# GpSimd's order within a decoder attention step: rotations and addition ahead of the scaling, in place of the scaling first

## The chip, the cores and the metric

The kernel runs on one core of one Trainium2 chip. The metric is device microseconds of one execution; the time of the kernel before is the median of three runs.

## The reference, cut to what matters

The program computes `x + attention branch(layernorm(x)) + decoder(layernorm(x))` for x of 2 x 1024 x 128. The change touches the decoder alone: four layers of causal attention with rotary positions (16 query heads, 4 key heads, width 64) and a mixture of eight experts.

```python
q = q * c + _rot_half(q) * sn
k = k * c + _rot_half(k) * sn
scores = jnp.einsum('bhqd,bhkd->bhqk', q, k) / jnp.sqrt(jnp.asarray(HD, x.dtype))
scores = scores + causal_bias
attn = jax.nn.softmax(scores, axis=-1)
out = jnp.einsum('bhqk,bhkd->bhqd', attn, v)
...
for e in range(E):
    h = jax.nn.silu(x @ wg[e]) * (x @ wu[e])
    out = out + comb[..., e:e + 1] * (h @ wd[e])
```

The softmax is not normalised before the product with the values. The kernel sums the exponentials over the keys (the denominators), and scales the product by their reciprocals afterwards.

## The kernel before, in words

A decoder layer is one block (`layer_block`, L878): attention first, then 32 parts of expert work. Attention goes over 32 pairs of heads with one half of the queries (512) each. A pair whose queries are the first half takes 3 steps, one of the second half 7, so a layer has 160 steps (`STEPS`, L57); a step is one block of 128 keys, the last one of a pair a double. Each engine has its own list of instructions, written out step by step, and waits on semaphores that count.

What the engines do in step s:

- **TensorE (PE)** computes the scores of step s (L1228, L1238), and two steps late the product of the exponentials with the values (L1258). Between them it does "units" that a planner (`schedule`, L195) places by due times: projections of the coming pairs (L745), coarse scores (L765) from which the maxima for the softmax are found, a transposition of these maxima (L812), and the unit "denominators" (L802, L806), which sums over the 128 partitions what has been added up so far. It is placed four steps after the pair's last step (`DEN_LAG`).
- **ScalarE (ACT)** takes the exponential (L1137), rounds the rotated queries (`high`, L538), copies results out of the banks (L646, L684, L1118), and turns denominators into reciprocals in two instructions, logarithm (L659) and exponential of its negative (L661).
- **VectorE (DVE)** adds the exponentials of one head of the pair to the running sum (L923), two steps late; it reduces the coarse scores (L563, L565), multiplies by the cosine (L515) and makes the low parts (L545).
- **GpSimd (POOL)** masks the diagonal blocks (L1045), multiplies by the sine and adds (`sines`: L522, L525, three steps after the projection), adds the exponentials of the other head (L1057, two steps late), and scales the product by the reciprocals (`store`, L1064).
- **SyncE (SP)** issues the transfers: the swap of halves for the rotation (L461) and the maxima's rows (L473).

The scaling of a pair, `store(h)`, waits for the reciprocals of the same step's denominators (`s_recip`) and for ACT's copy of the product (`s_taken`). Who waits for it: ACT's logarithm of the next pair (L658, `s_stored`), three or seven steps later, and PE's output product (L785). Who waits for POOL's addition: PE's denominators (L799), and ACT's exponential five steps on (L1134). Who waits for the rotation: ACT's rounding (L532).

In a layer, 31 of the 32 scalings stand in the step loop; the last stands behind it, at L1092, among the expert work. In 2 of these 31 steps (6 and 83) a rotation stands beside the scaling (two in step 6, one in step 83). In all 31 an addition does: of 384 columns in 15 of them, of 512 in 16.

Of the kernel before, what the change touches and what calls it, by code (L numbers as in the profile page):

```python
# [84 lines left out]
def is_diagonal(s):  # L85
    h, kt = STEPS[s]
    return kt >= 4 * PAIRS[h][1]
# [14 lines left out]
def products(s):  # L102


    q0 = first_query(s)
    if is_double(s):
        return [(0, q0, 0), (1, q0 + P, q0 + P)]
    return [(0, q0, q0)]


def masks_until(s):
    return sum(len(products(k)) for k in range(s + 1) if is_diagonal(k))


def adds_until(s):

    return sum(STEPS[k][1] > 0 for k in range(s + 1))
# [223 lines left out]
MAIN_UNITS = [u for parts in UNITS_AT for units in parts for u in units]  # L341
# [11 lines left out]
def units_at(s, part=None):  # L353

    if not 0 <= s < STEP_COUNT:
        return range(0)
    start = sum(len(units) for parts in UNITS_AT[:s] for units in parts)
    ends = [start]
    for units in UNITS_AT[s]:
        ends.append(ends[-1] + len(units))  # L360
    return range(ends[0], ends[-1]) if part is None else range(ends[part], ends[part + 1])


def ropes_at(s):

    return [LAYER_PLAN.ropes.index(MAIN_UNITS[n]) for n in units_at(s) if MAIN_UNITS[n][0] in ("key", "query")]
# [6 lines left out]
def mixed_of(m, h):  # L373

    return m.mixed[:, h % MIXED, :]
# [142 lines left out]
def sines(pool, m, plan, r):  # L518

    to = m.swapped[r % ROPES][:, :]  # L520
    pool.wait_ge(m.s_swap[r % ROPES], 4 * 16 * (r // ROPES + 1))
    pool.tensor_tensor(to, to, m.sin[:, rope_positions(plan.ropes[r])], ALU.mult).then_inc(m.s_sin, 1)  # L522
    pool.wait_ge(m.s_sin, r + 1)
    pool.wait_ge(m.s_cos, r + 1)
    pool.tensor_tensor(m.rotated[r % ROPES][:, :], m.rotated[r % ROPES][:, :], to, ALU.add).then_inc(m.s_rotated, 1)  # L525
# [352 lines left out]
def layer_block(nc, m, d, layer):  # L878
# [8 lines left out]
    with nc.Block() as block:  # L887
        @block.sync
        def _(sp):

            sp.dma_start(m.wo[:, :, :], d["wo_pairs"][layer]).then_inc(m.s_load_wo, 16)
            sp.dma_start(m.ln2[:, :], d["ln2_w"][layer].rearrange("(c o) -> c o", o=1)).then_inc(m.s_load_moe, 16)
            sp.dma_start(m.wr[:, :], d["wr"][layer]).then_inc(m.s_load_moe, 16)
            for v in range(WRING):
                load_expert(sp, m, d, layer, v)
            transfers(sp, m, plan, MAIN_UNITS)
            if not last:

                sp.wait_ge(m.s_unit, LAST_PROJECTION + 1)
                sp.wait_ge(m.s_hT, 2)  # L900
                load_projections(sp, m, d, layer + 1)
            for v in range(WRING, len(VISITS)):
                if not last:
                    transfers(sp, m, plan, {13: next_units()[0:5], 14: next_units()[5:7], 15: next_units()[7:14]}.get(v, ()))
                sp.wait_ge(m.s_down_unit, FCH * (v - WRING + 1))
                load_expert(sp, m, d, layer, v)
            if not last:
                transfers(sp, m, plan, next_units()[14:])
                for k in range(SHIFTS):
                    sp.wait_ge(m.s_shift[k], 2 * 16 * plan.shifts_until(LAYER_PAIRS + k))  # L910

        @block.vector
        def _(dve):
            def add(s):

                h, kt = STEPS[s]
                dve.wait_ge(m.s_masked if is_diagonal(s) else m.s_probs, masks_until(s) if is_diagonal(s) else s + 1)
                dve.wait_ge(m.s_pv, s - kt + 1)
                _, q0, column = products(s)[0]
                if kt > 1:  # L920
                    dve.wait_ge(m.s_add_v, adds_until(s - 1))
                to = m.prob_sum[h % 3][:, 0, q0:]
                dve.tensor_tensor(to, to, m.probs[s % PROBS][:, 0, column:column + HALF - q0], ALU.add).then_inc(m.s_add_v, 1)  # L923
# [112 lines left out]
        @block.gpsimd  # L1036
        def _(pool):
            def mask(s):

                h, kt = STEPS[s]  # L1040
                pool.wait_ge(m.s_probs, s + 1)
                v = m.probs[s % PROBS] if kt else m.prob_sum[h % 3]
                for _, _, column in products(s):
                    part = v[:, :, column:column + P]
                    pool.affine_select(out=part, in_=part, compare_op=ALU.is_ge, fill=0.0, base=0, pattern=[[0, 2], [1, P]],  # L1045
                                       channel_multiplier=-1).then_inc(m.s_masked, 1)

            def add(s):

                h, kt = STEPS[s]  # L1050
                pool.wait_ge(m.s_masked if is_diagonal(s) else m.s_probs, masks_until(s) if is_diagonal(s) else s + 1)
                pool.wait_ge(m.s_pv, s - kt + 1)
                _, q0, column = products(s)[0]
                if kt > 1:
                    pool.wait_ge(m.s_add_p, adds_until(s - 1))
                to = m.prob_sum[h % 3][:, 1, q0:]
                pool.tensor_tensor(to, to, m.probs[s % PROBS][:, 1, column:column + HALF - q0], ALU.add).then_inc(m.s_add_p, 1)  # L1057

            def store(h):

                pool.wait_ge(m.s_recip, h + 1)
                pool.wait_ge(m.s_taken, h + 1)
                to = mixed_of(m, h)
                pool.tensor_tensor(to, to, m.recip[:, :], ALU.mult).then_inc(m.s_stored, 1)  # L1064

            def split(v):

                b, e = VISITS[v]
                w, slot = v % WRING, v % SPLITS
                pool.wait_ge(m.s_expert[w], 3 * 16 * (v // WRING + 1))  # L1070
                if v >= SPLITS:
                    pool.wait_ge(m.s_up, FCH * (v - SPLITS + 1))
                else:
                    pool.wait_ge(m.s_scores, (START[29], START[30], STEP_COUNT)[v])
                pool.tensor_copy(m.w_hi[slot], m.wgu[:, w, :]).then_inc(m.s_w_hi, 1)
                pool.wait_ge(m.s_w_hi, v + 1)
                pool.tensor_tensor(m.w_lo[slot], m.wgu[:, w, :], m.w_hi[slot].bitcast(F32), ALU.subtract).then_inc(m.s_w_lo, 1)

            for s in range(STEP_COUNT + ADD_LAG):
                if s < STEP_COUNT and is_diagonal(s):  # L1080
                    mask(s)
                for n in units_at(s):
                    if MAIN_UNITS[n][0] == "denominators":
                        store(MAIN_UNITS[n][1])
                for r in ropes_at(s - SIN_LAG):
                    sines(pool, m, plan, r)
                if 0 <= s - ADD_LAG < STEP_COUNT and STEPS[s - ADD_LAG][1] > 0:
                    add(s - ADD_LAG)
                if s == START[30] + 2:
                    split(0)  # L1090
            split(1)
            store(LAYER_PAIRS - 1)  # L1092
            ropes = len(plan.ropes) - 4
            for v in range(2, len(VISITS)):
                split(v)
                if last:
                    continue
                if v == 12:
                    for r in range(ropes, ropes + 2):
                        sines(pool, m, plan, r)  # L1100
                if v == 13:
                    sines(pool, m, plan, ropes + 2)
                if v == 14:
                    sines(pool, m, plan, ropes + 3)
# [992 lines left out]
```

## Time and profile before

| | |
|---|---|
| median of 3 runs | 3437.09 us (3429.57 to 3439.58) |
| profiled execution: its own time | 3430.86 us |
| profiled execution: span, first to last instruction | 3428.7 us |
| mean granted TensorE clock | 0.957 |
| PE busy, of the span | 3020.1 us (88%) |
| DVE busy | 2217.5 us (65%) |
| ACT busy | 1649.3 us (48%) |
| POOL busy | 1613.5 us (47%) |

A profile row names the line, the engine, the operation and the tiles written and read; "idle before" is the time for which that engine did nothing just ahead of the instruction, and the name behind the arrow is what ended it. In a timeline the first number is the start in microseconds from the span's start, the second the time taken. The four layers' attention stretches begin at 548.5, 1270.9, 1991.4 and 2712.1 us and last about 537 us each; the rows of single steps are all from the second. PE's busy time counts matmuls whose ends are modelled.

### The profile page before, as it was taken

The numbers are of one execution on the slowest core, as the hardware profiler recorded it, in microseconds if no ns is written. First come the engines' busy times: TensorE is split into PE (matmuls) and PEld (weight loads), VectorE is DVE, ScalarE is ACT, GpSimd is POOL, SyncE is SP. The second block draws the span as 40 slices with busy tenths as digits, with TensorE's granted clock in tenths as the row PEclk, the third lists the DMA queues.
The fourth block names the chain that finished last, engine by engine and source line by source line (L and its number), as shares of the span: only waits on it lengthen the run. The fifth ranks groups of instructions, "written<-read, shape, count | busy, mean of one in ns | idle before, by whom it ended". The sixth has DMA issues, their size and how long they took to land. (4 is left out here: it accounts for less than half of the span.)

```text
span 3428.7 us, 53078 instructions
## 1 busy us (share of the span) xinstructions
PE 3020.1 (88%) x18216; PEld 1655.8 (48%) x18216; DVE 2217.5 (65%) x4574; ACT 1649.3 (48%) x2175; POOL 1613.5 (47%) x1618
## 2 busy tenths in 40 slices
PE   5777766989989998999988989899899899999998
PEld 2213223444445864444447744444458644444477
DVE  6436335785775557767775667858746578677654
ACT  3784873445545335455543344455443344554431
POOL 0000005667655227677652255776542276776521
PEclk9998987999999999999999999999999999999999
DMA  2000002001000111001000120010001200100011
GB/s 57 2 5 7 3 24 56 17 20 26 17 14 19 39 55 26 17 20 32 7 17 28 41 53 17 20 28 14 10 19 48 55 17 17 32 20 11 4 33 48
DMA packets 87080, 85.40 MB, mean 25 GB/s; under 512 B 17824, under 2 KB 64032, under 8 KB 86816
## 3 DMA queue, kind: packets, MB, share of 16 engines
q1 hardware_dynamic: 86816, 82.02, 9.3%
q8 instruction: 149, 2.44, 0.3%
q14 instruction: 115, 0.94, 0.1%
HBM read 36.35 MB, written 2.10 MB: 11 GB/s over the span
## 5 line engine op out<-in xcount | busy, mean ns | idle before, releaser
L1137 ACT ACTIVATE probs<-banks 128x1024 f32<-128x1024 f32 (+1 forms) x512 | 496.9, 971 | 497.8 <-PE banks L1238 475.3
L1057 POOL TENSOR_TENSOR prob_sum<-prob_sum,probs 128x512 f32<-128x512 f32 (+2 forms) x512 | 612.0, 1195 | 17.7 <-POOL prob_sum L1057 17.6
L923 DVE TENSOR_TENSOR prob_sum<-prob_sum,probs 128x512 f32<-128x512 f32 (+2 forms) x512 | 461.0, 900 | 142.0 <-PE banks L1258 70.3
L1258 PE MATMUL banks<-probs,values 128*64 128x512 f32 (+3 forms) x2560 | 507.7, 493 | 0.0
L563 DVE TENSOR_REDUCE earlier<-banks 128x1 f32<-128x512 f32 x512 | 328.2, 681 | 155.0 <-PE banks L765 154.9
L1064 POOL TENSOR_TENSOR mixed<-mixed,recip 128x512 f32<-128x512 f32 x128 | 167.4, 1308 | 484.0 <-ACT recip L661 484.0
L765 PE MATMUL banks<-k_hi,q_hi 64*128 64x512 f32 (+3 forms) x1536 | 319.5, 412 | 41.0 <-ACT q_hi L538 13.3
L565 DVE CUSTOM_DVE_ANT_0 unused<-banks,causal 128x128 f32<-128x128 f32 (+3 forms) x512 | 229.8, 486 | 192.1 <-PE banks L765 184.6
L1045 POOL TENSOR_SCALAR_AFFINE_SELECT probs<-probs 128x256 f32<-128x256 f32 x448 | 255.3, 583 | 152.3 <-ACT probs L1137 147.1
L1228 PE MATMUL banks<-q_hi,k_hi 64*128 64x512 f32 (+2 forms) x1536 | 289.1, 399 | 35.9 <-PEq L436 15.2
L522 POOL TENSOR_TENSOR swapped<-swapped,sin 128x512 f32<-128x512 f32 x160 | 221.0, 1381 | 209.0 <-DMA swapped<-raw 209.0
L967 DVE TENSOR_TENSOR probs<-banks,mixed 128x1024 f32<-128x1024 f32 x128 | 156.7, 1224 | 245.8 <-ACT mixed L1162 117.5
L1162 ACT ACTIVATE mixed<-banks 128x1024 f32<-128x1024 f32 x128 | 131.5, 1028 | 371.8 <-PE banks L1278 371.6
L565 DVE CUSTOM_DVE_ANT_0 unused<-banks,causal,earlier 128x128 f32<-128x128 f32 (+3 forms) x512 | 260.8, 546 | 75.4 <-PE banks L765 61.0
L765 PEld LDWEIGHTS banks<-k_hi,q_hi 64*128 64x128 f32 x1536 | 150.2, 190 | 314.5 <-issue 186.3
L1228 PE MATMUL banks<-q_hi,k_lo 64*128 64x512 f32 (+2 forms) x1536 | 253.1, 351 | 0.0
L1228 PE MATMUL banks<-q_lo,k_hi 64*128 64x512 f32 (+2 forms) x1536 | 252.8, 351 | 0.0
L1313 PEld LDWEIGHTS banks<-wd,probs 128*128 128x128 f32 x2048 | 245.5, 191 | 14.0 <-issue 6.2
L1228 PEld LDWEIGHTS banks<-q_hi,k_hi 64*128 64x128 f32 x1536 | 141.9, 190 | 228.1 <-issue 161.3
L1238 PE MATMUL banks<-shift,shift_one 64*128 64x512 f32 (+1 forms) x1280 | 251.8, 386 | 0.0
L1313 PE MATMUL banks<-wd,probs 128*128 128x128 f32 x2048 | 250.6, 276 | 0.0
L525 POOL TENSOR_TENSOR rotated<-rotated,swapped 128x512 f32<-128x512 f32 x160 | 225.5, 1409 | 34.9 <-DVE rotated L515 23.9
(186 smaller groups left out, 5058.2 us busy)
## 6 DMA issues: line engine op xcount, KB each, us to landing
swapped<-raw SPq DMA_DIRECT2D x640, 64.0 KB, 2.0
wgu<-in_wg_dram SPq DMA_DIRECT2D x64, 128.0 KB, 2.1
wgu<-in_wu_dram SPq DMA_DIRECT2D x64, 128.0 KB, 2.3
wd<-in_wd_dram SPq DMA_DIRECT2D x64, 128.0 KB, 2.3
shift<-maxrow SPq DMA_DIRECT2D x256, 2.0 KB
wq<-in_wq_pairs_dram SPq DMA_DIRECT2D x4, 512.0 KB, 3.6
wo<-in_wo_pairs_dram SPq DMA_DIRECT2D x4, 512.0 KB, 3.7
mixed<-in_x_dram SPq DMA_DIRECT2D x2, 512.0 KB, 5.1
```

What stands on the lines that cost most here:

```text
L525: pool.tensor_tensor(m.rotated[r % ROPES][:, :], m.rotated[r % ROPES][:, :], to, ALU.add).then_inc(m.s_rotated, 1)
L563: dve.reduce_max(m.earlier[:, i, qb:qb + 1], bank[:, 0:HALF], AX.X).then_inc(m.s_max, 1)
L565: dve.tensor_tensor_reduce(out=m.unused[i][:, 0:keys], in0=bank[:, 0:keys], in1=m.causal[:, HALF - keys:HALF], scale=1.0, scalar=m.earlier ...
L765: mm = pe.matmul(m.bank[plan.banks[n][i]][:, 0:keys], m.q_hi[q_slot(h)][rows, qb * P:(qb + 1) * P], m.k_hi[k_slot(kh)][rows, gp, 0:keys], ...
L923: dve.tensor_tensor(to, to, m.probs[s % PROBS][:, 0, column:column + HALF - q0], ALU.add).then_inc(m.s_add_v, 1)
L1045: pool.affine_select(out=part, in_=part, compare_op=ALU.is_ge, fill=0.0, base=0, pattern=[[0, 2], [1, P]], channel_multiplier=-1).then_inc ...
L1057: pool.tensor_tensor(to, to, m.probs[s % PROBS][:, 1, column:column + HALF - q0], ALU.add).then_inc(m.s_add_p, 1)
L1137: act.activation(to[:, :, q0:HALF], scores[:, :].rearrange("p (k q) -> p k q", k=2)[:, :, q0:HALF], ACT.Exp, scale=1.0 / math.sqrt(HD)).th ...
L1228: pe.matmul(scores[:, i * HALF + column:i * HALF + column + HALF - q0], stationary[rows, gp, t % 4 * P:(t % 4 + 1) * P], moving[rows, q0:H ...
L1238: mm = pe.matmul(to, m.shift_one[rows, :], shift, start=False, stop=True, skip_group_check=True)
L1258: mm = pe.matmul(heads[i * HD:(i + 1) * HD, q0:HALF], m.values[k_slot(kh)][:, (kt + x) % 4, g * HD:(g + 1) * HD], probs[:, i, column:colum ...
L1313: mm = pe.matmul(m.down_bank[:, tt * C:(tt + 1) * C], m.act_in[i % 2][:, tt * P:(tt + 1) * P], m.wd[:, n % WRING, f, :], start=(f == 0 and ...
```

## The change

In a step's list on POOL, the scaling moves from behind the mask to behind the addition. Its operation, its waits and the numbers that the semaphores count to are the same.

```diff
             for s in range(STEP_COUNT + ADD_LAG):
                 if s < STEP_COUNT and is_diagonal(s):
                     mask(s)
-                for n in units_at(s):
-                    if MAIN_UNITS[n][0] == "denominators":
-                        store(MAIN_UNITS[n][1])
                 for r in ropes_at(s - SIN_LAG):
                     sines(pool, m, plan, r)
                 if 0 <= s - ADD_LAG < STEP_COUNT and STEPS[s - ADD_LAG][1] > 0:
                     add(s - ADD_LAG)
+                for n in units_at(s):
+                    if MAIN_UNITS[n][0] == "denominators":
+                        store(MAIN_UNITS[n][1])
                 if s == START[30] + 2:
                     split(0)
```

## Rows read from the trace of the kernel before

**Rows 1.** Busy time by engine (columns in its first line), second layer's attention.

```profile
core 0: us, PE busy (x) PEld busy (x) DVE busy (x) ACT busy (x) POOL busy (x), PEclk, DMA share, GB/s
1271.00:1808.00 537.00, 494.52 (x3078) 240.69 (x3079) 388.09 (x827) 266.39 (x375) 360.02 (x361) 0.97 0.10 24
```

**Rows 2.** POOL's groups by shape, second layer's attention: busy, mean | idle before.

```profile
L1057 POOL TENSOR_TENSOR prob_sum<-prob_sum,probs 128x512 f32<-128x512 f32 x64 | 89.5, 1398 | 0.0
...
L1064 POOL TENSOR_TENSOR mixed<-mixed,recip 128x512 f32<-128x512 f32 x31 | 40.6, 1310 | 115.8 <-ACT recip L661 115.8
```

**Rows 3.** Waits of PE, second layer's attention: us in total, times, longest.

```profile
PE banks L812 <- DVE maxima L565: 19.4, 9, 7.0
PE banks L812 <- DVE earlier L563: 4.4, 2, 2.7
...
PE banks L1258 <- POOL probs L1045: 1.8, 1, 1.8
...
PE banks L802 <- POOL prob_sum L1057: 0.9, 2, 0.6
...
PE banks L765 <- ACT recip L659: 0.9, 1, 0.9
...
PE banks L765 <- ACT raw L646: 0.4, 1, 0.4
```

**Rows 4.** Timeline, steps 21 to 24.

```profile
1353.39 1.28 POOL L1064 TENSOR_TENSOR mixed<-mixed,recip 128x512 f32<-128x512 f32 x1 [1.30 <-ACT recip L661]
...
1354.63 1.46 POOL L1057 TENSOR_TENSOR prob_sum<-prob_sum,probs 128x384 f32<-128x384 f32 x1
...
1362.80 1.29 POOL L525 TENSOR_TENSOR rotated<-rotated,swapped 128x512 f32<-128x512 f32 x1
...
1364.65 0.59 ACT L659 ACTIVATE recip<-banks 128x512 f32<-128x512 f32 x1
...
1365.29 0.45 PE L765 MATMUL banks<-k_hi,q_hi 64*128 64x384 f32 x2 [0.90 <-ACT recip L659]
```

**Rows 5.** Timeline, steps 69 to 85.

```profile
1517.86 1.28 POOL L1064 TENSOR_TENSOR mixed<-mixed,recip 128x512 f32<-128x512 f32 x1 [7.32 <-ACT recip L661]
...
1528.55 0.27 PE L812 MATMUL banks<-ident,maxima 128*8 128x128 f32 x1 [0.42 <-DVE maxima L565]
...
1534.94 0.65 PE L802 MATMUL banks<-prob_sum,ones 128*64 128x512 f32 x2 [0.36 <-POOL prob_sum L1057]
...
1561.26 1.54 POOL L1064 TENSOR_TENSOR mixed<-mixed,recip 128x512 f32<-128x512 f32 x1 [1.08 <-ACT recip L661]
...
1570.94 1.08 PE L802 MATMUL banks<-prob_sum,ones 128*64 128x512 f32 x4 [0.57 <-POOL prob_sum L1057]
```

**Rows 6.** One line's instructions, whole run: duration ns min/median/max, first and last start.

```profile
L923 DVE TENSOR_TENSOR prob_sum<-prob_sum,probs x512: 407/693/1785, 558.7 to 3251.0; 128x512 f32<-128x512 f32 x80, 128x384 f32<-128x384 f32 x46, 128x256 f32<-128x256 f32 x45
L563 DVE TENSOR_REDUCE earlier<-banks x512: 670/680/693, 615.9 to 3218.8; 128x1 f32<-128x512 f32 x171
```

**Rows 7.** Timeline, step 41 and the step after.

```profile
1421.73 1.29 POOL L1064 TENSOR_TENSOR mixed<-mixed,recip 128x512 f32<-128x512 f32 x1 [5.17 <-ACT recip L661]
...
1422.97 1.28 POOL L1057 TENSOR_TENSOR prob_sum<-prob_sum,probs 128x512 f32<-128x512 f32 x1
1423.09 1.71 DVE L923 TENSOR_TENSOR prob_sum<-prob_sum,probs 128x512 f32<-128x512 f32 x1
1424.20 0.87 POOL L1045 TENSOR_SCALAR_AFFINE_SELECT probs<-probs 128x256 f32<-128x256 f32 x1
...
1425.04 1.27 POOL L1057 TENSOR_TENSOR prob_sum<-prob_sum,probs 128x512 f32<-128x512 f32 x1
1425.26 1.59 DVE L515 TENSOR_TENSOR rotated<-raw,cos 128x512 f32<-128x512 f32 x1
```

**Rows 8.** Timeline, step 12.

```profile
1323.57 1.44 POOL L1057 TENSOR_TENSOR prob_sum<-prob_sum,probs 128x384 f32<-128x384 f32 x1
...
1324.07 1.48 DVE L515 TENSOR_TENSOR rotated<-raw,cos 128x512 f32<-128x512 f32 x1
```

## The prediction

> **What bounds the kernel now.** I read the busy time by stage first, then who waits for whom in one layer's attention, then single steps in the timeline. In attention PE is busy for 494.5 of 537 us at a granted clock of 0.97 of full speed, so 42.5 us per layer are idle; POOL works for 360 us [rows 1]. PE is the bound, and POOL can change the end only through PE's idle time. POOL's largest hole is the wait for the reciprocals: 115.8 us before 31 scalings, 3.7 us each, in one layer [rows 2]. That is the time the change puts the addition into. But it is POOL's idle time and not PE's: what PE itself waits for is DVE's maxima above all, 23.8 us, and POOL directly for only 2.7 us, of which 1.8 us lie before the first scaling of the layer and can't change [rows 3]. So the change is worth what POOL's lateness costs PE at second hand, and what it does to DVE.
>
> **The change part by part.** Nothing is added or removed: 124 scalings (31 in each of four layers) stand behind the addition of their step, and in 2 steps per layer behind rotations too. No transfer is issued by POOL here. The expert work, the first branch and the scaling behind the loop are as before.
>
> *POOL, ahead of the moved scaling.* In step 21 POOL sits for 1.30 us until the reciprocals come; the addition of 1.46 us follows only behind the scaling [rows 4]. With the new order most of that addition fits into the hole, and the queue behind it comes 1.0 to 1.3 us earlier (the lower end because the next mask waits for its exponential). I followed POOL's queue on from each scaling to the next stall of PE, to see whether it ran without a hole:
>
> - Step 24: the queue runs from 1353.39 to the rotation at 1362.80; ACT's rounding waits for it, the logarithm behind that on ACT, and PE for the bank: 0.90 us [rows 4]. A rotation 1.0 us earlier removes all of it: 0.90.
> - Steps 76 and 85: PE's denominators wait 0.36 and 0.57 us for an addition whose queue goes back unbroken to the scalings at 1517.86 and 1561.26, before which POOL had sat for 7.32 and 1.08 us [rows 5]. At 1561.26 it is step 83, where the rotation moves ahead too. Both gains exceed the stalls: 0.93.
> - Step 72: PE waits 0.4 us for ACT behind a late rotation [rows 3]. I cost it at nothing: DVE's reductions, begun before that stall, end PE's next wait, in step 73 at 1528.55, which grows by what step 72 gives [rows 5].
>
> That is 1.83 us per layer, 7.3 us in four. I assume that the layers repeat; the written order is the same in each.
>
> *The scaling itself, later.* Behind the addition it starts when the reciprocals come, or later where the hole is short: at most by the addition and, in step 83, by rotations; about 3 us. ACT's logarithm of the next pair is three steps off or more, and the output product of a group comes four steps behind its last scaling. Cost nothing; without that cover, the lateness itself.
>
> *DVE, beside it.* DVE's additions have both inputs in SBUF and take 0.407 to 1.785 us, while its reductions out of the banks take 0.670 to 0.693 whatever POOL does [rows 6]. In the timeline the long ones stand where POOL's work covers their start. In step 41 DVE's addition starts at 1423.09, 0.12 us behind POOL's, and takes 1.71 us against a median of 0.69 [rows 6, 7]: 1.02 lost. With POOL's addition already done in the hole of 5.17 us, DVE's runs free. Part comes back: the mask, now at 1424.20, also moves up, and POOL's next addition begins at its end, 1424.3 by estimate; it holds up the product with the cosine till 1425.55, and that product, 0.65 to 0.7 us alone, ends at 1426.2 where it now ends at 1426.85: 0.65 us earlier [rows 7]. In step 12 that product takes 1.48 us behind POOL's addition of 1.44 [rows 8]; in the new order a mask stands there, and I estimate 0.4 us saved; step 15 has the same picture, another 0.4. Behind each of the three stretches PE waits for the transposed maxima, so DVE's gain reaches PE: 1.45 us per layer, 5.8 in four. But DVE's queue meets POOL's everywhere, and the moved addition now lies where DVE ran free during POOL's wait. No row shows the new collisions. Bounds: each of PE's 11 waits for the maxima per layer [rows 3] could lose one full holdup, 1.785 - 0.693 = 1.09 us, or gain one: 44 x 1.09 = 48 us either way. I take half of the 5.8 as what stays, 2.9 us, near the middle, because POOL's sum of work is the same and only its place moves.
>
> **Sum.** 7.3 + 2.9 = 10.2 us less. Against the profiled execution's own time, 3430.86 us (the span of 3428.7 and 2.2 around it), that gives 3420.7 us; the median of the runs shown is 6.2 us above that execution, and against it the forecast is 3437.1 - 10.2 = 3427 us. A measurement of this kernel can tell about 0.3%, 10.3 us, from no change: the forecast lies on that line.
>
> **The rivals.**
>
> *Given back.* The stalls removed return at DVE's or PE's next wait, as I took for step 72. For: PE waits for DVE nine times as long as for POOL [rows 3]. Against: ACT and POOL end the three stalls I count, and no DVE instruction stands in the queues behind them [rows 4, 5]. It gives 0 to 4 us less: 3433 to 3437.
>
> *DVE gains more.* The holdups behind the scaling go in many stretches and not three. Half of 1.09 us in each of 11 waits is 6 us per layer, 24 in four; with the 7.3 that is 31 less; a more likely half of it, 15 less, gives 3422, the whole 3406. For: POOL sits for 5.17 and 7.32 us before two of the scalings shown [rows 5, 7], so that the addition is over before DVE's starts. Against: a step's scaling itself still stands in DVE's way.
>
> *DVE is held up: slower.* POOL's and DVE's additions of one step are released by the same exponential. Today the scaling's wait keeps POOL's away; in the new order both can start together, POOL's 1.27 us against DVE's 0.69. If DVE loses 1.09 us in half of PE's 44 waits for the maxima, that is 24 us more, less the 7.3: 3437 + 17 = 3454. It decides from 7 such losses on. Against: POOL mostly gets there first, since DVE's addition stands behind reductions. The Trainium skill, page "SBUF — State Buffer", section "Who interferes with whom", says that a DVE instruction with two SBUF inputs contends with a GpSimd instruction that reads SBUF, and that whichever issues first keeps the shared ports for its whole length. By that rule a holdup could be the whole 1.27 us of POOL's addition, and this rival 28 - 7.3, or 3458; the trace's range of 0.407 to 1.785 against the reductions' constant time agrees with the contention, and its longest holdup is the figure I use.
>
> *It does not do what it says.* Where the addition were not ready before the reciprocals come, POOL would wait as before. Its inputs are two steps old and the denominators' unit comes behind the value product that it also waits for, so I give this nothing of its own; it would look like "given back".
>
> **How the numbers follow.** Forecast (3420 to 3433) 0.47, half on either side of the line; given back 0.26; DVE gains more 0.19; DVE held up 0.08. Faster by over 0.3%: 0.24 + 0.19 = 0.43. Within: 0.23 + 0.26 + 0.01 = 0.50. Slower: 0.07. The likeliest time is 3427 us. The range reaches from DVE's whole gain, 3406, to no gain with the few microseconds by which these runs differ, 3440; it leaves out the slower case and little else.
>
> **What would show it.** Right: POOL's idle time moves from before the scaling to before masks, with under 2.5 us on average left before L1064; PE's waits for the logarithm (0.9) and for POOL's addition (0.9) go; ACT's waits for rotations shrink; the value of "PE waits for DVE's maxima" falls by one or two microseconds per layer. Wrong: those two waits of PE stay; PE's waits for the maxima grow by as much as the others fall (given back); the mean of DVE's L923 rises (held up); or an output product waits for L1064 inside the loop.

## The result and the profile after

The changed kernel takes 3402.8 us (median of 6 runs, 3400.0 to 3410.1) beside 3438.3 us for the kernel before (6 runs, 3429.6 to 3441.2): ratio 0.9904, interval [0.9889, 0.9919]: 33 us less by the ratio, 35.5 by the medians. The profiled execution took 3402.04 us, with a span of 3399.9. The prediction was 3427 us, and the time lies below the low end of its range, 3406.

**Where the time went.** Instructions and their counts are the same on every engine; only GpSimd's order differs. The busy time by stage, over the four layers' attention (from the first exponential of a layer to its last), here for the kernel before; columns as in the first line:

```profile
core 0: us, PE busy (x) PEld busy (x) DVE busy (x) ACT busy (x) POOL busy (x), PEclk, DMA share, GB/s
548.50:1084.10 535.60, 494.44 (x3059) 239.82 (x3061) 386.07 (x826) 266.24 (x374) 356.00 (x356) 0.97 0.10 24
...
sum 2142.20, PE 1973.64 PEld 958.66 DVE 1546.76 ACT 1064.23 POOL 1426.50; mean PE 493.41 PEld 239.67 DVE 386.69 ACT 266.06 POOL 356.62
```

The same view of the changed kernel:

```profile
core 0: us, PE busy (x) PEld busy (x) DVE busy (x) ACT busy (x) POOL busy (x), PEclk, DMA share, GB/s
554.20:1079.80 525.60, 490.18 (x3059) 237.78 (x3061) 385.77 (x826) 267.13 (x374) 351.28 (x356) 0.97 0.10 24
...
sum 2106.40, PE 1962.56 PEld 952.01 DVE 1544.33 ACT 1067.88 POOL 1405.19; mean PE 490.64 PEld 238.00 DVE 386.08 ACT 266.97 POOL 351.30
```

The four stretches are 2142.2 - 2106.4 = 35.8 us shorter, which is the whole gain. (The work ahead of the first stretch, which the change doesn't touch, took 548.5 us in the one profile and 554.2 in the other; over all the profiles of this study it lay between 548 and 556.) DVE's busy time is nearly the same, 1546.8 and 1544.3. What fell is PE's: its idle time (length less busy time) went from 168.6 to 143.8 us, 24.7 less, and its busy time is some 11 us less at the same number of instructions.

**POOL**, its groups by shape in the second layer's attention; [rows 2] are those of before:

```profile
L1057 POOL TENSOR_TENSOR prob_sum<-prob_sum,probs 128x512 f32<-128x512 f32 x64 | 88.7, 1386 | 39.5 <-PE banks L1258 38.0 <-ACT probs L1137 1.3
L1045 POOL TENSOR_SCALAR_AFFINE_SELECT probs<-probs 128x256 f32<-128x256 f32 x112 | 57.4, 526 | 63.6 <-ACT probs L1137 60.5 <-PE banks L1258 3.0
L1064 POOL TENSOR_TENSOR mixed<-mixed,recip 128x512 f32<-128x512 f32 x31 | 41.5, 1338 | 45.6 <-ACT recip L661 45.6
```

The hole ahead of the scalings fell from 115.8 to 45.6 us, 1.5 us each, and lies now ahead of masks and additions, as the change intends.

**PE's waits** in the second layer's attention, to be read against [rows 3]: us in total, times, longest.

```profile
PE banks L812 <- DVE maxima L565: 18.1, 9, 5.9
PE banks L765 <- DVE earlier L563: 3.5, 2, 2.4
PE banks L812 <- DVE earlier L563: 2.6, 2, 1.9
...
PE banks L1258 <- POOL probs L1045: 1.8, 1, 1.8
...
PE banks L765 <- ACT recip L659: 0.7, 1, 0.7
...
PE banks L802 <- POOL prob_sum L1057: 0.6, 2, 0.4
```

The waits for POOL's addition and for ACT's logarithm give 0.3 and 0.2 us. What DVE ends gives more. Step by step in this layer (stalls of PE in us, before to after; a stall counts to the step whose exponential was the last to begin before its end): 14: 0.65 to 0; 17: 2.69 to 1.90; 24: 2.22 to 0.70; 37: 1.40 to 0.58; 44: 0.37 to 0; 46: 1.96 to 0.87; 72: 0.40 to 0; 85: 0.57 to 0; 98: 1.76 to 0.74; 101: 0.42 to 0; 117: 1.04 to 0.42; 137: 6.97 to 5.89. Part is given back: 38: 0 to 1.15; 52: 1.70 to 2.37; 58: 1.74 to 2.23; 90: 0 to 0.53; 119: 0.93 to 2.36. The list recurs in the other layers, most of it within 0.1 us, so it is the order and not chance.

**Step 17** shows how. The timeline of the kernel before (start, duration, engine, line; idle before in brackets):

```profile
1331.95 1.29 POOL L1064 TENSOR_TENSOR mixed<-mixed,recip 128x512 f32<-128x512 f32 x1 [1.53 <-ACT recip L661]
...
1332.64 1.14 DVE L545 TENSOR_TENSOR q_lo<-rotated,q_hi 128x512 fp32r<-128x512 f32 x1
...
1333.19 1.45 POOL L1057 TENSOR_TENSOR prob_sum<-prob_sum,probs 128x384 f32<-128x384 f32 x1
...
1333.70 1.49 DVE L515 TENSOR_TENSOR rotated<-raw,cos 128x512 f32<-128x512 f32 x1
...
1337.76 0.27 PE L812 MATMUL banks<-ident,maxima 128*8 128x128 f32 x1 [2.69 <-DVE earlier L563]
```

The same step in the changed kernel's timeline:

```profile
1326.45 1.38 POOL L1064 TENSOR_TENSOR mixed<-mixed,recip 128x512 f32<-128x512 f32 x1 [0.56 <-ACT recip L661]
...
1327.55 0.82 DVE L545 TENSOR_TENSOR q_lo<-rotated,q_hi 128x512 fp32r<-128x512 f32 x1
1327.79 0.86 POOL L1045 TENSOR_SCALAR_AFFINE_SELECT probs<-probs 128x256 f32<-128x256 f32 x1
...
1328.30 0.89 DVE L515 TENSOR_TENSOR rotated<-raw,cos 128x512 f32<-128x512 f32 x1
...
1331.75 0.27 PE L812 MATMUL banks<-ident,maxima 128*8 128x128 f32 x1 [1.90 <-DVE earlier L563]
```

Before, scaling and addition stand back to back on POOL for 2.7 us, and two operations of DVE with two inputs in SBUF fall into them: 1.14 and 1.49 us. With the addition done before the scaling, they take 0.82 and 0.89: 0.92 us less on DVE, 0.79 us less at PE's stall.

**Step 41**, the changed kernel's timeline, against [rows 7]:

```profile
1412.79 1.29 POOL L1064 TENSOR_TENSOR mixed<-mixed,recip 128x512 f32<-128x512 f32 x1 [3.36 <-ACT recip L661]
1412.94 1.29 DVE L563 TENSOR_REDUCE earlier<-banks 128x1 f32<-128x512 f32 x2 [2.03 <-PE banks L765]
...
1414.15 0.68 DVE L923 TENSOR_TENSOR prob_sum<-prob_sum,probs 128x512 f32<-128x512 f32 x1
...
1414.96 0.41 POOL L1045 TENSOR_SCALAR_AFFINE_SELECT probs<-probs 128x256 f32<-128x256 f32 x1 [0.88 <-PE banks L1258]
...
1415.29 0.68 DVE L515 TENSOR_TENSOR rotated<-raw,cos 128x512 f32<-128x512 f32 x1
1415.34 1.77 POOL L1057 TENSOR_TENSOR prob_sum<-prob_sum,probs 128x512 f32<-128x512 f32 x1
```

DVE's addition takes 0.68 us where it took 1.71, and the product with the cosine 0.68 where it took 1.59. The second is a matter of 0.05 us: DVE starts first, and now POOL's addition is the one that is stretched, to 1.77 us.

### The profile page after: what moved, and what is told of

Same layout as the page of the kernel before. It is cut to its first block and busy times, and to the rows that moved or that the text cites. A ratio compares the mean times of both kernels' runs of the same rounds, so it can differ in the third digit from the quotient of the medians.

```text
span 3399.9 us, 53078 instructions
## 1 busy us (share of the span) xinstructions
PE 3016.3 (89%) x18216; PEld 1652.0 (49%) x18216; DVE 2217.3 (65%) x4574; ACT 1653.1 (49%) x2175; POOL 1590.2 (47%) x1618
## 5 line engine op out<-in xcount | busy, mean ns | idle before, releaser
L923 DVE TENSOR_TENSOR prob_sum<-prob_sum,probs 128x512 f32<-128x512 f32 (+2 forms) x512 | 457.3, 893 | 149.9 <-PE banks L1258 77.3
L563 DVE TENSOR_REDUCE earlier<-banks 128x1 f32<-128x512 f32 x512 | 328.1, 681 | 156.6 <-PE banks L765 156.5
L565 DVE CUSTOM_DVE_ANT_0 unused<-banks,causal 128x128 f32<-128x128 f32 (+3 forms) x512 | 229.7, 485 | 184.6 <-PE banks L765 177.1
L1045 POOL TENSOR_SCALAR_AFFINE_SELECT probs<-probs 128x256 f32<-128x256 f32 x448 | 228.9, 524 | 254.5 <-ACT probs L1137 242.1
L1228 PE MATMUL banks<-q_hi,k_hi 64*128 64x512 f32 (+2 forms) x1536 | 287.4, 397 | 30.3 <-PEq L436 15.2
L565 DVE CUSTOM_DVE_ANT_0 unused<-banks,causal,earlier 128x128 f32<-128x128 f32 (+3 forms) x512 | 260.7, 546 | 64.7 <-PE banks L765 48.6
L1064 POOL TENSOR_TENSOR mixed<-mixed,recip 128x512 f32<-128x512 f32 x128 | 171.5, 1340 | 200.2 <-ACT recip L661 200.2
L1228 PE MATMUL banks<-q_hi,k_lo 64*128 64x512 f32 (+2 forms) x1536 | 251.7, 349 | 0.0
L1228 PE MATMUL banks<-q_lo,k_hi 64*128 64x512 f32 (+2 forms) x1536 | 251.3, 349 | 0.0
L1228 PEld LDWEIGHTS banks<-q_hi,k_hi 64*128 64x128 f32 x1536 | 141.5, 189 | 225.3 <-issue 156.6
```

Of the source, the lines that this page charges most:

```text
L563: dve.reduce_max(m.earlier[:, i, qb:qb + 1], bank[:, 0:HALF], AX.X).then_inc(m.s_max, 1)
L565: dve.tensor_tensor_reduce(out=m.unused[i][:, 0:keys], in0=bank[:, 0:keys], in1=m.causal[:, HALF - keys:HALF], scale=1.0, scalar=m.earlier ...
L1228: pe.matmul(scores[:, i * HALF + column:i * HALF + column + HALF - q0], stationary[rows, gp, t % 4 * P:(t % 4 + 1) * P], moving[rows, q0:H ...
```

## The experiments

The two theories: **lateness** (POOL's queue stands behind the wait for the reciprocals, and what comes late from POOL stalls PE) and **reads** (POOL's reads of SBUF behind the scaling stretch DVE's two-input operations, and DVE is what PE waits for). Three batches, in which the kernel before had medians of 3442.5, 3437.7 and 3440.1 us; each ratio is against its own batch.

For every profile I split the four attention stretches in three: PE's idle time (length less busy time), the clock's loss (length times one minus the mean granted clock) and the rest. The rest is 1900 to 1907 us in all, near to PE's work at the full clock; so two kernels differ here by their idle time plus the clock's loss, to within some 7 us (idle time at half the clock counts in both). These columns are one profiled execution each. The last two are means over all runs of a kernel (45 for the kernel before): the whole span times one minus the granted clock, and what is left of the span without that. Their standard errors are 1 to 4 and 1 to 3 us.

```
kernel            ratio    length   PE idle  clock's loss  rest     all runs: clock's loss  span without it
before            1        2142.2   168.6    68.1          1905.5   154.8                   3282.7
changed           0.9904   2106.5   143.8    59.7          1902.9   148.0                   3254.3
rot_only          0.9955   2131.0   162.2    63.7          1905.1   145.5                   3278.8
add_only          0.9945   2129.9   154.4    75.7          1899.8   157.3                   3262.8
three_only        0.9919   2112.8   149.8    59.5          1903.5   145.7                   3262.1
fill_write        0.9896   2105.5   153.8    46.8          1904.9   136.2                   3267.9
fill_write_long   0.9916   2112.3   152.9    53.0          1906.3   141.1                   3267.9
fill_copy         0.9995   2140.5   165.3    74.2          1901.0   159.5                   3276.1
fill_read         1.0041   2158.6   188.7    63.7          1906.2   157.2                   3296.8
before_write      0.9924   2105.3   148.2    54.9          1902.2   141.4                   3265.3
next_step         0.9995   2154.8   164.2    91.1          1899.5   165.2                   3268.4
next_step_first   0.9975   2133.4   166.0    60.3          1907.1   142.9                   3284.6
add_first         0.9951   2129.5   153.9    73.7          1901.9   156.8                   3264.9
```

By the last two columns the change is worth 28.4 us without the clock, and 6.8 us of the clock's loss. Between other kernels the clock moves by more than that, and a ratio alone does not tell the two apart.

### Each half alone

```diff
                     mask(s)
+                for r in ropes_at(s - SIN_LAG):
+                    sines(pool, m, plan, r)
                 for n in units_at(s):
                     if MAIN_UNITS[n][0] == "denominators":
                         store(MAIN_UNITS[n][1])
-                for r in ropes_at(s - SIN_LAG):
-                    sines(pool, m, plan, r)
```

Scaling behind the rotations, ahead of the addition: only steps 6 and 83 differ.

> Order in a step: mask, rotations, scaling, addition. Only steps 6 and 83 of a layer differ from the kernel before. Theory A (POOL's lateness reaches PE through ACT and the denominators): PE's wait at step 85 (0.57 us) goes, 1 us per layer at most, ratio 0.998 to 1.000. Theory B (POOL's addition no longer holds up DVE's two-input operations behind the scaling): nothing, 0.999 to 1.001. Both say that the whole gain of the change lies elsewhere.

Measured: 3425.5 us, 0.9955 [0.9941, 0.9969], a miss for both. In the profile the stall of step 85 (0.57) is gone, and steps 6 and 7 are shorter (in the second layer 2.24 to 1.14 and 3.19 to 2.81). By the ratio two steps per layer would be worth nearly half of the change. The clock says otherwise: all six runs were granted 0.957 or 0.958, where the kernel before had 0.955 on average, so that some 9 us are the clock's and only 3.9 us are left without it. Step 6's stall takes either about 0.65 or 2.25 us in layers of one profile of the changed kernel, so that part is not the order's. Why the clock fell less is not shown.

```diff
                     mask(s)
+                if 0 <= s - ADD_LAG < STEP_COUNT and STEPS[s - ADD_LAG][1] > 0:
+                    add(s - ADD_LAG)
                 for n in units_at(s):
                     if MAIN_UNITS[n][0] == "denominators":
                         store(MAIN_UNITS[n][1])
                 for r in ropes_at(s - SIN_LAG):
                     sines(pool, m, plan, r)
-                if 0 <= s - ADD_LAG < STEP_COUNT and STEPS[s - ADD_LAG][1] > 0:
-                    add(s - ADD_LAG)
```

> Order in a step: mask, addition, scaling, rotations. 31 additions per layer move, no rotation does. Both theories: nearly the whole change, ratio 0.988 to 0.993. If the rotations carry it, 0.998 or more.

Measured: 3422.1 us, 0.9945 [0.9927, 0.9962]. Less than expected. This edit also puts the addition ahead of the rotations in all steps, which the change does not do; in the profiles PE's idle time falls by 14 us, but the clock's loss rises by 8 (over all runs by 2.5).

```diff
-                    if MAIN_UNITS[n][0] == "denominators":
+                    if MAIN_UNITS[n][0] == "denominators" and STEPS[s][1] == 3:
                         store(MAIN_UNITS[n][1])
...
                     add(s - ADD_LAG)
+                for n in units_at(s):
+                    if MAIN_UNITS[n][0] == "denominators" and STEPS[s][1] != 3:
+                        store(MAIN_UNITS[n][1])
```

The new order only in 15 steps (6 to 24 and 83 to 104; the expectation counts one too few).

> The changed order only where the step with the scaling belongs to a pair of three steps (14 of 31 per layer; step 104's and step 24's too, which are a long pair's first), the order of before in the other 16. By the stalls of the two traces: steps 14, 17, 24, 85, 98 and 101 give about 4 us per layer, the long pairs' steps 37 to 64 and 117 to 137 about 1 to 2. Theory B: most of the gain, ratio 0.991 to 0.995. Theory A would put it where POOL sits longest, in the long pairs: 0.996 to 1.000.

Measured: 3410.0 us, 0.9919 [0.9897, 0.9942]: most of the gain from half of the scalings. The stalls of steps 14, 17, 24, 85, 98 and 101 change as in the changed kernel, those of 46 and 137 stay.

### Reads or lateness

Four kernels with the changed order, and spare work of POOL behind each of the 31 scalings of a layer. They differ in that one line:

```diff
                         store(MAIN_UNITS[n][1])
+                        pool.memset(m.spare[:, :, :], 0.0)
...
+    m.spare = m.sb("spare", [P, 2, HALF])
```

The others have `pool.tensor_tensor(m.spare[:, 0, :], m.cos[:, 0:HALF], m.sin[:, 0:HALF], ALU.add)` (fill_read), `pool.tensor_copy(m.spare[:, 0, :], m.cos[:, 0:HALF])` (fill_copy), or the memset on a tile of 3 x 512 columns (fill_write_long).

> The changed order, with a write of 1024 columns of zeros (about 1.06 us by the 512-column write of 0.53 in the trace of before) by POOL behind each of the 31 scalings per layer: POOL is as late behind the scaling as in the kernel before, but reads nothing there. Theory A: the gain is lost, ratio 0.997 to 1.000. Theory B: the gain stays, 0.988 to 0.993, and PE's waits for DVE in steps 14, 17, 46 and 98 stay as short as in the changed kernel.

> The same with an addition of two 512-column constants (1.27 us) in place of the write: POOL is late and reads as in the kernel before. Theory A: 0.997 to 1.000, as the write. Theory B: DVE is held up again behind the scaling, 0.995 to 1.000, and 0.4% or more above the kernel with the write.

> The changed order with a GpSimd memset of 1536 columns behind each of the 31 scalings; by the 0.954 us that 1024 columns took it should take some 1.43 us, about as long as the reading fill's median of 1.47. It asks whether the reading fill lost its 1.45% because it reads or because it is 0.5 us longer than the writing one. Reads hold up VectorE: ratio 0.989 to 0.993, with the stalls in steps 14, 17, 46 and 98 short as in the changed kernel. Length alone: 1.000 to 1.005, with those stalls back at 0.65, 2.7, 1.97 and 1.77 us.

> The same with a GpSimd copy of 512 columns of the constant (one input in SBUF, not two). If any SBUF read of GpSimd holds up VectorE's two-input operations: 0.994 to 1.002, less than the reading fill only as far as the copy is shorter, and VectorE's additions longer than with the writing fill. If only a two-input operation does: 0.989 to 0.992, VectorE's additions as with the writing fill.

Measured: fill_write 3406.0 us, 0.9896 [0.9877, 0.9915]; fill_read 3456.8 us, 1.0041 [1.0025, 1.0057]; fill_write_long 3411.0 us, 0.9916 [0.9902, 0.9930]; fill_copy 3437.9 us, 0.9995 [0.9984, 1.0006]. Groups by line of fill_read (busy, mean ns | idle before and what ended it):

```profile
L923 DVE TENSOR_TENSOR prob_sum<-prob_sum,probs 128x512 f32<-128x512 f32 (+2 forms) x512 | 485.2, 948 | 146.7 <-PE banks L1259 78.6 <-POOL probs L1045 56.0 <-ACT probs L1138 4.4
...
L1089 POOL TENSOR_TENSOR spare<-cos,sin 128x512 f32<-128x512 f32 x124 | 188.0, 1516 | 0.0
...
L515 DVE TENSOR_TENSOR rotated<-raw,cos 128x512 f32<-128x512 f32 x160 | 177.5, 1113 | 31.5 <-ACT raw L646 30.6
```

The same view of fill_write_long:

```profile
L923 DVE TENSOR_TENSOR prob_sum<-prob_sum,probs 128x512 f32<-128x512 f32 (+2 forms) x512 | 448.3, 876 | 150.1 <-PE banks L1259 77.2 <-POOL probs L1045 61.9 <-ACT probs L1138 4.4
...
L1089 POOL MEMSET spare<- 128x1536 f32 x124 | 171.1, 1380 | 0.0
...
L515 DVE TENSOR_TENSOR rotated<-raw,cos 128x512 f32<-128x512 f32 x160 | 154.7, 971 | 32.2 <-ACT raw L646 31.4
...
L802 PE MATMUL banks<-prob_sum,ones 128*64 128x512 f32 x512 | 141.7, 631 | 23.0 <-POOL prob_sum L1057 14.6 <-DVE maxima L565 7.4 <-DVE prob_sum L923 1.0
```

And of fill_copy:

```profile
L923 DVE TENSOR_TENSOR prob_sum<-prob_sum,probs 128x512 f32<-128x512 f32 (+2 forms) x512 | 465.0, 908 | 146.6 <-PE banks L1259 76.4 <-POOL probs L1045 57.5 <-ACT probs L1138 4.3
...
L515 DVE TENSOR_TENSOR rotated<-raw,cos 128x512 f32<-128x512 f32 x160 | 164.0, 1029 | 31.9 <-ACT raw L646 31.0
...
L1089 POOL COPY spare<-cos 128x512 f32<-128x512 f32 x124 | 104.1, 840 | 0.0
```

The long write and the two-input read keep POOL busy about as long, 171 and 188 us, but they lie 1.2% apart. The shorter copy, which also reads, loses the whole gain of time; the long write keeps nearly all of it. The stalls say why (second layer, steps 14, 17, 46, 98, 137): 0.92, 2.96, 1.95, 1.76 and 6.97 us with the reading fill, which is the kernel before again; 0, 1.88, 0.88, 0.74 and 6.09 with the long write, which is the changed kernel. PE's idle time agrees: 152.9 us with the long write, 188.7 with the read.

Lateness does exist, and the ratio hides it: with the long write PE waits 14.6 us in all for POOL's addition, where the changed kernel has 1.9 and the kernel before 4.9. PE is idle 9.1 us longer than in the changed kernel, 10.0 with the short write, and over all runs both take 13.6 us more without the clock. They lose 7 and 12 us less to the clock, and that is why their times stay within 0.3% of the changed kernel's. No run shows whether the lateness brings the better clock.

The Trainium skill, page "SBUF — State Buffer", section "Who interferes with whom", has the rule: a DVE instruction with two SBUF inputs contends with a GpSimd instruction that reads SBUF, and not with one that only writes it. The three fills agree, 0.9995 and 1.0041 for the two that read, 0.9916 for the one that writes.

```diff
                 if 0 <= s - ADD_LAG < STEP_COUNT and STEPS[s - ADD_LAG][1] > 0:
-                    add(s - ADD_LAG)
+                    add(s - ADD_LAG, any(MAIN_UNITS[n][0] == "denominators" for n in units_at(s)))
```

before_write is the same from the other side: the order of before, but in the steps with a scaling POOL's addition behind it becomes, at the same place and with the same waits, a memset of 1024 columns of the spare tile. That part of the denominators is left out.

> The order of before (scaling ahead of the addition), but POOL's addition of the 31 steps with a scaling is left out, and a write of 1024 columns of zeros to a spare tile stands in its place behind the same waits: POOL is as late as before and reads nothing there. This part of the denominators is not added up. Theory A (lateness): as before, ratio 0.997 to 1.002. Theory B (POOL's reads behind the scaling hold up DVE): 0.989 to 0.994, with PE's waits for DVE in steps 14, 17, 24, 46 and 98 down to what the changed kernel shows (0, 1.9, none, 0.9, 0.7 us).

Measured: 3410.2 us, 0.9924 [0.9898, 0.9951], as the reads theory had it. Without any change of order, the stalls of steps 14, 17, 46, 98 and 137 are 0, 1.78, 0.87, 0.56 and 6.18 us, while those that lateness explains are there (in step 24 0.89 for POOL's addition and 0.82 for the logarithm, in step 85 0.57). PE's idle time is 20.4 us below the kernel before and 4.4 above the changed one; without the clock the runs give 17.4 and 11.0. (It is a little less late than the kernel before: its memset takes 0.95 us, the addition in its place 1.2 to 1.4.)

### Other places for the scaling

```diff
                     add(s - ADD_LAG)
+                for n in units_at(s - 1):
+                    if MAIN_UNITS[n][0] == "denominators":
+                        store(MAIN_UNITS[n][1])
```

In next_step the scaling stands at the end of the step after; in next_step_first behind the mask of the step after (the loop of before, with `units_at(s - 1)`).

> The scaling at the end of the next step, when the reciprocals are there: POOL never waits in front of it. Theory A: the rest of POOL's wait (200 us over the run) is worth something: 0.5% below the changed kernel. Theory B: lateness is worth nothing, and only where the scaling's reads then fall counts: within 0.4% of the changed kernel (ratio 0.987 to 0.995 to before).

> The scaling in the next step behind the mask, ahead of rotations and addition: POOL again does not wait in front of it, but the addition stands right behind the scaling as in the kernel before. Theory A: as the kernel with the scaling at the next step's end, or better by the earlier store. Theory B: additions behind the scaling hold DVE up again: 0.2% or more above that kernel, 0.991 to 1.000.

Measured: next_step 3434.6 us, 0.9995 [0.9976, 1.0013]; next_step_first 3430.1 us, 0.9975 [0.9961, 0.9988]. Both miss. That POOL hardly waits for reciprocals gains next to nothing in time, and my guess of which of the two would be better was wrong as well. The two differ in kind: over all runs next_step takes 14.3 us less without the clock and loses 10.4 of them to the clock, next_step_first gains nothing without it (3284.6 beside 3282.7) and 11.9 of the clock. In next_step's profile the clock's loss is 23 us more than before (that execution was at the upper end of its runs, 3423.6 to 3449.7). Part of the loss has this place: in the third layer's step 24 PE waits 2.36 us, and behind that it runs at half the clock, which it does not in the kernel before, where the same step has two shorter stalls, 1.32 and 0.90 us. The row of next_step's timeline:

```profile
2094.78 0.44 PE L765 MATMUL banks<-k_hi,q_hi 64*128 64x384 f32 x2 [2.36 <-ACT recip L659]
```

The stretches ahead of that stall, behind it, and the next, in its busy time by stretch (PEclk is the third number from the end):

```profile
2088.00:2093.00 5.00, 4.07 (x28) 1.84 (x24) 4.73 (x10) 1.35 (x2) 4.92 (x6) 1.00 0.00 0
2095.70:2099.10 3.40, 3.40 (x18) 1.89 (x16) 2.79 (x7) 1.55 (x3) 1.03 (x1) 0.50 0.01 2
2099.10:2104.00 4.90, 4.90 (x31) 2.13 (x29) 2.04 (x5) 3.02 (x5) 1.29 (x1) 1.00 0.02 3
```

Half the clock is 1.2 of 2.4 GHz; PE is busy throughout that stretch, and two scores of 512 columns (L1228) take 0.63 us there where they take 0.40 ahead of the stall. Such stretches per layer: 5 to 8 before, 6 in the changed kernel, 4 or 5 with the short writing fill, 9 or 10 in next_step.

```diff
                     mask(s)
+                if 0 <= s - ADD_LAG < STEP_COUNT and STEPS[s - ADD_LAG][1] > 0:
+                    add(s - ADD_LAG)
                 for r in ropes_at(s - SIN_LAG):
                     sines(pool, m, plan, r)
-                if 0 <= s - ADD_LAG < STEP_COUNT and STEPS[s - ADD_LAG][1] > 0:
-                    add(s - ADD_LAG)
```

add_first, the changed kernel with the addition ahead of the rotations, is as far from the expected end as it could be while the scaling still stands last.

> Mask, addition, rotations, scaling: the addition ahead of the rotations in all steps. If what counts is that the scaling stands last (lateness, or no read behind it): 0.988 to 0.993, as the changed order. If the place of each of GpSimd's reads against VectorE's queue decides: the product with the cosine is released early in a step and meets the addition now, so that the stalls behind steps with a rotation come back: 0.993 to 0.999.

Measured: 3423.5 us, 0.9951 [0.9939, 0.9964]: half of the gain is lost, as the place of each read would have it. Idle time is 10 us more than in the changed kernel and the clock's loss 14 us more, 6 to 8 half-clock stretches per layer; over all runs it is 10.6 us without the clock and 8.8 of it. Its split is that of add_only, within some 2 us in each column: both put the addition ahead of the rotations. So it is not enough that the scaling is last. No version that ran is better than the changed one; the short writing fill, 0.9896, is the same within the intervals.

## Why the prediction was wrong

Both mechanisms are real, but the one I gave the smaller term did the larger part, and a third, the clock, was not there. **The failed step is the sum's term for DVE, 2.9 us**: "I take half of the 5.8 as what stays, 2.9 us, near the middle, because POOL's sum of work is the same and only its place moves." The place is what counts. DVE's busy time in attention stayed the same, 1546.8 to 1544.3 us, so holdups did not vanish on the sum; they moved away from the operations that a stall of PE stands behind. The stalls that the reading fill brings back and the long write does not (14, 17, 46, 98 and 137) give 0.65 + 0.79 + 1.09 + 1.02 + 1.08 = 4.6 us per layer, 18.5 in four. Net of what came back elsewhere, PE's waits that end in L563 or L565 fell from 131.4 to 115.0 us over the run, by 16.4; the kernels that are late but do not read there (the two writing fills and before_write) keep 15 to 20 us of the idle time's gain, and 15 to 17 in the runs without the clock. All of this stands against 2.9. The rival "DVE gains more" named it and put 24 on it; it had a chance of 0.19.

- *Only three stretches counted.* I followed steps 12, 15 and 41 in the timeline and put their gain at 1.45 us per layer. Their stalls (14, 17, 46) alone gave 2.5; steps 98 and 137 were not in the sum. In step 41 I wrote that "part comes back" and put the product with the cosine 0.65 us earlier. It ended 1.94 us earlier, counted from the reduction's start (4.97 to 3.03 us behind it), because POOL's next addition came 0.05 us behind it and not ahead of it.
- *Step 24, 0.90 by an earlier rotation.* The wait for the logarithm fell only to 0.70. What went was a stall of 1.33 us just ahead of it in the same step, for DVE's reduction, that was not in the sum; with the writing fills PE waits there again, 0.88 us for POOL's addition with the short one, 1.03 for DVE's with the long one. The logarithm does come 1.5 us earlier, but PE comes 1.33 us earlier too and still waits there: the term was for the wrong wait.
- *Steps 76 and 85, 0.93.* Step 85's stall went, 0.57; step 76's stayed, 0.35, and 0.20 came in step 86. before_write, which takes nothing of the lateness away, keeps both at 0.36 and 0.57.
- *Step 72, nothing.* I held that the next stall, step 73's, would take back the 0.40. It went and step 73 did not grow (0.42 to 0.35): the queue of DVE that ends that stall had itself become shorter.
- *The scaling itself, later: nothing.* Right: no output product waits for it in the loop.
- *"Given back".* It happens, 1.15 in step 38, 1.43 in step 119, 0.67 and 0.49 in steps 52 and 58, 0.53 in step 90, but the listed stalls fall by more; in all 24.7 us of PE's idle time are gone, where the sum had 10.2.
- *Lateness, 7.3 us.* As a size it can stand: the kernels that bring it back without reads cost 4.4, 9.1 and 10.0 us of PE's idle time against the changed kernel, and 11 to 14 over all runs without the clock. That this shows so little in their time (0.9896 to 0.9924) is the clock's doing. The waits it was added up from were partly other ones, as steps 24 and 76 show.
- *The clock was not in the sum at all.* Its loss fell from 68.1 to 59.7 us in the attention of these two profiles. With the idle time that makes 33 of the 35.8 us. Over all runs of the two kernels it is 154.8 to 148.0, 6.8 us (standard error about 2), two thirds of what the whole sum forecast. How the order brings it about stays open: one layer of the kernel before alone varied from 14.8 to 19.5 us.

"What would show it" came true in part: 1.5 us on average are left ahead of L1064, and ACT's waits for rotations shrank, for the queries' rounding from 134.4 to 77.5 us. But PE's waits for the logarithm and for POOL's addition did not go; they fell to 0.7 and 0.6, and that they stay was named as a sign of being wrong. The waits for the maxima fell by 3.1 us in this layer, 23.8 to 20.7, where I had written one or two. L923's mean fell from 900 to 893 ns, too little to show anything: a mean over a line doesn't tell which of its instructions somebody waits for.

## What to carry to other kernels

When an instruction with two SBUF inputs moves on GpSimd, follow VectorE's queue through every stretch that ends in a stall of the bound engine, not GpSimd's own lateness; equal sums of work say nothing, since the place decides whom a holdup hurts. To tell a contention from a delay, put in spare work of equal length once with reads and once without. Before a ratio is read as a matter of stalls, take out of every run what the granted clock cost it, the span times one minus the clock.

## What the runs showed of the hardware

- In the two cases followed, the one that started first kept its speed and the other was stretched. In step 41 POOL's addition started 0.12 us ahead of DVE's and took 1.28 us, DVE's 1.71 [rows 7]; in the changed kernel DVE's product started 0.05 us ahead of POOL's addition and took 0.68, POOL's 1.77.
- A GpSimd copy with only one input in SBUF is enough to hold VectorE up: with 0.84 us of it behind each scaling the ratio was 0.9995, with 1.38 us of memset 0.9916; PE was idle for 165.3 and 152.9 us.
- Idle time and the clock's loss need not go together. add_first has the same idle time as the short writing fill, 153.9 and 153.8 us, but loses 73.7 us to the clock and not 46.8, and takes 0.5% longer. It is not one execution's chance: the granted clock was 0.954 or 0.955 in all six runs of add_first, and 0.957 to 0.962 in the four of the fill. Their stalls lie in different places; no run here shows behind which of them the clock falls.
